# One pool of six PSUM banks for all stages of a two-layer cross-attention kernel, with a new order of work

## The edit

The strings in BANKS now place every stage, `st` and the Gram products (`rd`) too, in any of banks 0 to 5, in both layers. Every claim waits for the reader of its bank's last user; `st` no longer waits for the exponential two chunks before but for that reader, and the two setup projections and the last two items of the tail (`zt2`, `y2`) are in the same bookkeeping. The lists in ORDER are new for all five engines. They hold the same items as before, in another sequence. No instruction's operands change but for the bank.

```diff
 ORDER = {
     "PE": """
-        setup q qx vk vk keys1 q keys1 sc warm sc sc sc sc vk mt warm sc warm warm sc warm sc sc st sc st qx rd rd st q
-        mt st st rd rd rd sc warm sc st sc sc st st sc rd rd st st ot ot rd sc sc rd mt sc sc sc rd vw st st mt vw st rd
...
+        setup qx q vk vk vk keys1 keys1 q warm warm warm warm warm sc sc sc sc sc sc sc mt sc qx sc q sc st st st st rd
+        mt st warm rd rd rd rd sc sc sc sc st st st sc rd rd st st sc ot ot mt rd sc rd sc vw sc sc rd st st st mt rd rd
...
     "SP": """
-        late0 xd xr kd qxd qd xd xd xd mtd kd qd qxd mtd qd mtd kd mtd qxd qxd mtd kd xd xd xd qd mtd mtd kd late1 qd
...
+        xd xd xd late0 xr kd qxd qd kd mtd qd qxd mtd qd mtd qxd mtd kd xd xd xd mtd kd qxd qd mtd mtd xd kd qd mtd qxd
...
 BANKS = {
-    "q": "0110011144551154",
...
     "sc":
-    "1010101010101011001010010101010010100101110101010101001110100010101100011100101005410104104050450105040545140550150010444145050145045010151151404405505045141410",
...
+    "3250154215214015010210433215502320125122545405020331051305235303551023014125152501453435015243242302052540245330531320345123441414415202204531515502453414113523",
...
+    "st":
+    "0101053224031050220104143545310153135023232025251502325212014523402542121531530245343430510303540303232353021430404234053151414023432545240324312523520125335021",
+    "rd": "52413532450231451523131344510345035253453151202531543135321342340421205054314001",
...
 def bank_users():
 
-    plan, last, used = {}, {}, {}
+    plan, used = {}, {}
+    last = {(bank, quadrant): ("keys0", 0, 0) for bank in (2, 4) for quadrant in range(4)}
...
         if what == "rd":
-            users = [("u", k, 4 + (g + k) % 2)] + [("pv", 2, 7)] * (k == 3)
+            users = [("u", k, int(BANKS["rd"][used.get("rd", 0)]))] + [("pv", 2, 7)] * (k == 3)
+            used["rd"] = used.get("rd", 0) + 1
+        elif what == "setup":
+            users = [("setup", bank, bank) for bank in range(2, 6)]
+        elif what == "keys1":
+            users = [("keys1", 2 * k + half, 3 + 2 * half - k) for half in range(2)]
+        elif what in ("zt2", "y2"):
+            users = [(what, 0, 2 if what == "zt2" else 3)]
...
+    if what == "st":
+        return "exp_done", 5 * g + k + 1
...
             def st(g, c):
...
-                if g == 0 and c == 0:
-                    pe.wait_ge(setup_sb, SETUP)
-                need(pe, exp_done, 5 * g + (c - 1))
+                bank = claim_bank(pe, "st", g, c)
                 for n in range(2):
                     pair = 2 * c + n
-                    last = nc.tensor.matmul(ps[:, 2 + (g + c) % 2, n * S:(n + 1) * S],
+                    last = nc.tensor.matmul(ps[:, bank, n * S:(n + 1) * S],
```

More of the change, by code:

```diff
@@ L130 @@
     "PE": """
-        setup q qx vk vk keys1 q keys1 sc warm sc sc sc sc vk mt warm sc warm warm sc warm sc sc st sc st qx rd rd st q
-        mt st st rd rd rd sc warm sc st sc sc st st sc rd rd st st ot ot rd sc sc rd mt sc sc sc rd vw st st mt vw st rd
-        rd rd st st ot ot rd rd zt sc st st sc y sc rd rd sc st sc st st ot ot rd sc mt rd sc sc rd sc sc st st q zt st
-        st y vw rd rd vk ot st rd mt ot rd rd vw zt sc st st y st st sc sc rd sc sc rd rd st ot sc rd mt ot sc rd sc sc
@@ L135 @@
[L135 to L148, removed]
-    "ACT": """
[L150 to L167, removed]
@@ L168 @@
-    "DVE": """
[L169 to L184, removed]
@@ L185 @@
-    "POOL": """
[L186 to L190, removed]
+        setup qx q vk vk vk keys1 keys1 q warm warm warm warm warm sc sc sc sc sc sc sc mt sc qx sc q sc st st st st rd
@@ new lines @@
+        mt st warm rd rd rd rd sc sc sc sc st st st sc rd rd st st sc ot ot mt rd sc rd sc vw sc sc rd st st st mt rd rd
+        rd vw st st ot ot st st rd rd zt sc sc sc sc y rd rd st sc st st sc ot ot sc mt rd rd rd zt st sc q st st sc sc
+        y st rd rd vw vk ot ot st mt rd vw rd rd zt sc sc st st y sc st st sc sc rd rd rd sc mt ot ot st rd rd sc sc sc
+        st q st st zt sc vw qx vk st q mt y rd rd rd st st st ot ot vw rd rd zt st st st sc sc y sc sc sc rd rd vk ot ot
+        q sc sc rd rd mt sc sc sc rd sc sc sc st st vw st zt rd rd st y sc mt ot st ot zt rd rd rd st y sc st st vw rd
@@ new lines @@
+        rd st st sc sc ot ot mt rd rd rd sc sc sc zt st vk st st y st st yr rd rd rd vw mt ot ot zt rd rd vw sc st st y
+        st st sc st rd rd rd sc sc sc vk rd rd ot mt ot q sc sc q sc sc zt sc vw qx vw vw y mt st st sc sc st st rd rd
+        rd st ot ot st rd rd st st sc zt sc sc sc st y st rd rd rd ot ot rd rd mt sc zt sc sc q sc st st y st mt vw rd
+        rd vw vw st st ot ot st zt rd rd rd sc y st sc st sc st sc st sc rd rd rd ot ot mt rd rd sc zt sc sc sc q4 st sc
+        q ot st st y ot mt q st st sc pv pv st st sc zt st st sc sc st sc pv pv y sc sc sc mt pv pv sc ot sc ot vk zt ot
@@ new lines @@
+        st ot st y st st mt pv yr pv zt zt st y sc pv sc st sc st st sc sc st st ot pv pv pv ot mt y sc sc sc sc sc q zt
+        st st mt ot ot st st y zt st pv pv pv qx st st ot st st sc st sc sc sc sc pv pv pv ot y mt sc sc sc zt sc q st
+        sc ot st st ot st pv zt st y y mt q pv pv sc sc st st st st st sc sc sc sc sc ot mt ot sc pv pv pv sc zt sc vk
+        st mt y st ot ot st st st pv pv pv zt st ot st st st ot st sc sc sc sc sc yr y sc mt q sc sc pv pv pv sc sc st
+        st st st st ot zt pv mt ot pv pv y ot ot sc sc st st st st st sc sc pv sc pv zt zt mt sc pv sc sc sc ot y st st
@@ new lines @@
+        ot sc pv st st zt st y pv pv mt y ot ot sc sc sc st st st sc sc st st zt sc sc sc mt sc pv pv pv sc y ot st ot
+        mt st st st st zt pv pv pv st st st st y st ot ot pv pv pv zt ot ot y zt zt2 y yr y2 yr""",
+    "ACT": """
+        setup kh qh iplen qf qxh gram qxf qm km gram gram qf qxm qf kh keys1 qxf qxf keys1 qh km kh mtev qxh qm exp exp
+        exp qxm qh mtev qm exp exp otev1 exp exp exp otev2 exp stat stat exp mtev rsq otev1 exp exp mtev exp ipe km
+        otev2 exp stat exp stat exp kh exp rsq otev1 ztev otev2 exp exp exp ipe mtev stat stat km ztev rsq otev1 exp qh
+        exp exp exp qm otev2 kh ipe stat stat mtev exp rsq gram ztev exp exp otev1 exp exp km otev2 mtev stat stat exp
+        ipe exp kh exp exp rsq ztev otev1 qh qm qxh gram exp mtev qh ipe otev2 qxm qm exp exp stat stat exp rsq ztev
+        otev1 exp exp km exp otev2 ipe stat stat rsq qh mtev kh gram otev1 exp exp exp qm ipe ztev km otev2 mtev exp
+        stat stat exp rsq ztev otev1 exp exp exp ipe otev2 exp exp stat stat mtev rsq kh exp otev1 ztev exp exp exp exp
+        ipe km otev2 mtev stat stat rsq ztev otev1 exp exp exp exp wq1 otev2 exp kh km ipe mtev stat stat qh otev1 qm qh
+        rsq ztev kh qxh mtev exp exp exp exp ipe otev2 exp stat stat exp rsq qm exp exp ztev otev1 exp exp km otev2 ipe
+        stat stat rsq mtev ztev otev1 exp exp qh ipe mtev exp qxm otev2 kh exp stat stat exp ztev rsq km qm otev1 exp
+        exp exp exp exp otev2 ipe stat stat mtev rsq ztev otev1 kh otev2 exp qh stat km qm stat ipe mtev exp exp rsq exp
+        qh exp exp exp ztev otev1 exp exp exp otev2 mtev ipe otev1 otev2 ztev exp exp exp exp mtev otev1 ztev exp qm
+        ztev otev2 exp exp exp exp exp mtev otev1 qh ztev otev2 exp exp mtev qm exp exp exp kh otev1 otev2 ztev qxh exp
+        exp exp exp km exp qxm mtev otev1 ztev otev2 kh exp exp exp km exp qh ztev exp mtev qm kh qh otev2 otev1 exp exp
+        exp exp exp km mtev otev1 ztev otev2 qm mtev exp kh exp exp exp exp otev1 otev2 ztev exp exp exp exp km exp mtev
+        otev1 otev2 qh exp exp exp exp exp ztev qm mtev otev1 otev2 exp exp exp exp exp otev1 ztev ztev mtev otev2 exp
+        exp exp exp exp ztev otev1 mtev otev2 exp exp exp exp exp ztev mtev otev2 otev1 exp mtev exp exp exp exp ztev
+        otev1 exp otev2 exp exp exp exp otev1 otev2 ztev ztev ztev2""",
@@ new lines @@
+    "DVE": """
+        setup kmask kr vprep qr ql qxr vprep kl kmask qxl kr kl qr red red red red red neg red red red red vprep ql qxr
+        red neg qxl qr w w w w w red red red red red w neg w red on on ipa w red red red red wz neg w w ipm w w w wz ipr
+        on on ipa w w red red red red ysb w w red ipm neg red ipr w on on w ipa red red w qr ysb red red w wz ipm w neg
+        ipr on on ipa w wz vprep w w red red ysb red red red w neg w w ipm on on red w ipr red red red ipa red wz qr neg
+        w ipm qxr qr ysb w vprep w w ipr on wz ipa w w on red red red red red ipm ysb w neg ipr w on ipa on red qr red w
+        red red red vprep neg red red w ipm w wz red ipr w w ysb red on ipa w w on w ysb red wz neg ipm w w ipr red on
+        ipa w on w red red red red vprep neg ipm w ipr ysb yrsb w w w wz on on ipa w wz w red red ysb w w ipm w red red
+        red vprep neg w w ipr on on red qr red ipa red red qr red wz neg wz wz qxr ysb ipm red w red ipr w w ipa on w on
+        red red red w neg ysb ipm w red w w ipr ipa on on w w red red red red neg ipm ysb qr ipr w wz wz wz w on ipa on
```

(70 more changed lines are left out.)

## The computation

```python
# layer 0
q, k_t, v_t = heads(x @ W_q), heads(text @ W_k), heads(text @ W_v)       # 60 text rows
probs_t = softmax(einsum('bhsd,bhtd->bhst', q, k_t) * D**-0.5)
text_out = einsum('bhst,bhtd->bhsd', probs_t, v_t)
qsem = l2norm(einsum('bhst,bte->bhse', probs_t, text))                    # its norm needs the Gram matrix text text^T
fused = einsum('bhsd,bhnd->bhsn', q, k_ip) * D**-0.5 + 0.5 * einsum('bhse,bne->bhsn', qsem, l2norm(ip))
ip_out = einsum('bhsn,bhnd->bhsd', softmax(fused) * mask, v_ip)
x = (text_out + ip_out) @ W_out + b_out + x
# layer 1: plain cross-attention over 64 context rows, then @ Wo.T + bo + x
```

## Baseline

| | |
|---|---|
| median of the timed runs | 423.69 us (two runs, 421.98 and 425.4) |
| the profiled execution, its own time | 421.59 us |
| its span in the profile | 419.7 us |
| TensorE busy | 376.9 us (90%) |
| TensorE weight loads | 242.4 us (58%) |
| VectorE busy | 296.0 us (71%) |
| ScalarE busy | 210.2 us (50%) |
| GpSimd busy | 182.8 us (44%) |
| granted TensorE clock, mean | 0.984 |

### One profiled run, no edit

The page is one execution under the profiler, slowest core; times in us unless marked ns, Lnnn a source line. Parts: engine busy times, 40 slices in busy tenths (PEclk is TensorE's granted clock), DMA queues, the critical chain, the costliest instruction groups (busy, mean ns, idle before and its releaser), DMA issues.

```text
span 419.7 us, 13652 instructions
## 1 busy us (share of the span) xinstructions
PE 376.9 (90%) x5184; PEld 242.4 (58%) x5184; DVE 296.0 (71%) x816; ACT 210.2 (50%) x480; POOL 182.8 (44%) x504
## 2 busy tenths in 40 slices
PE   7879989889979989998989989989998999989896
PEld 5345555656735655665655756756665657456563
DVE  1636779795884895695886887999494866767653
ACT  2324443454444623544435646457557667365581
POOL 6101135736656872466546794876222524020000
PEclk9999999999999987999999999999999999998999
DMA  8364404016024122004023013231423414234144
GB/s 211 77 165 123 128 21 131 20 47 172 8 58 110 25 71 74 5 17 118 18 59 90 3 51 98 61 94 41 105 64 86 129 41 118 67 87 105 43 136 120
DMA packets 38668, 33.56 MB, mean 80 GB/s; under 512 B 7545, under 2 KB 35917, under 8 KB 38605
## 3 DMA queue, kind: packets, MB, share of 16 engines
q1 hardware_dynamic: 36589, 31.09, 28.5%
q10 hardware_dynamic: 2016, 1.61, 1.5%
HBM read 5.81 MB, written 2.62 MB: 20 GB/s over the span
## 4 chain that ended last, share of the span: by engine, by line
PE 43%; DVE 21%; SPq 15%; issue 8%; DMA 7%; POOL 3%; ACT 3%; DVEq 0%; ACTq 0%; POOLq 0%
PE ps L670 13%; SPq L653 7%; DVE mx L1272 6%; PE ps L780 5%; PE ps L810 5%; PE ps L852 4%; SPq L643 4%; DVE wt L1237 3%; DMA qs<-qpx 3%; PE ps L886 3%; SPq L634 3%; DMA wqj<-in_WQ 2%; DMA qs<-mt 2%; PE ps L911 2%; PE ps L962 2%
## 5 line engine op out<-in xcount | busy, mean ns | idle before, releaser
L1151 ACT ACTIVATE pt<-ps 128x512 f32<-128x512 f32 x160 | 90.7, 596 | 50.4 <-PE ps L810 49.4
L1272 DVE TENSOR_REDUCE mx<-ps 128x8 f32<-128x480 f32 (+3 forms) x192 | 106.1, 580 | 10.4 <-PE ps L780 10.1
L852 PE MATMUL ps<-pt,gram 64*32 64x256 f32 x1280 | 80.6, 380 | 1.1 <-ACT pt L1151 1.0
L780 PE MATMUL ps<-ks,qs 96*128 96x128 bf16 x640 | 57.8, 223 | 19.9 <-DMA qs<-qpx 7.0
L780 PEld LDWEIGHTS ps<-ks,qs 96*128 96x128 bf16 x640 | 40.6, 99 | 45.9 <-DVE mx L1272 14.0
L858 PE MATMUL ps<-pt,vb 64*32 64x256 f32 x640 | 61.8, 386 | 0.0
L829 PE MATMUL ps<-wt,cst 64*32 64x256 f32 x640 | 60.2, 376 | 0.2 <-DVE wt L1237 0.2
L1237 DVE TENSOR_TENSOR wt<-ps,pt 128x512 f32<-128x512 f32 x80 | 52.8, 680 | 7.5 <-PE ps L852 7.3
L810 PE MATMUL ps<-qs,ks 101*128 101x256 bf16 x320 | 55.0, 276 | 2.3 <-DMA qs<-mt 0.8
L852 PEld LDWEIGHTS ps<-pt,gram 64*32 64x32 f32 x1280 | 37.4, 106 | 16.5 <-issue 3.9
L810 PEld LDWEIGHTS ps<-qs,ks 101*128 101x128 bf16 x320 | 26.0, 98 | 18.5 <-ACT pt L1151 5.7
(11 more groups left out here) (132 smaller groups left out, 704.1 us busy)
## 6 DMA issues: line engine op xcount, KB each, us to landing
qs<-qp SPq DMA_DIRECT2D x90, 128.0 KB, 2.4
ks<-kp SPq DMA_DIRECT2D x96, 80.0 KB, 2.1
qs<-qpx SPq DMA_DIRECT2D x90, 32.0 KB, 1.9
xa<-in_xT SPq DMA_DIRECT2D x8, 160.0 KB, 2.6
out_T<-xa SPq DMA_DIRECT2D x7, 160.0 KB, 2.2
xa<-in_xT SPq DMA_DIRECT2D x8, 96.0 KB, 2.9
out_T<-xa SPq DMA_DIRECT2D x7, 96.0 KB, 2.3
qs<-mt SPq DMA_DIRECT2D x32, 20.0 KB
```

Of the source, the lines that this page charges most:

```text
L780: last = nc.tensor.matmul(ps[:, bank, n * 128:(n + 1) * 128], qs[0:KR, slot, pair, c:c + 128], ks[0:KR, slot, pair, b2, :], start=True, st ...
L852: last = nc.tensor.matmul(ps[T * hh + 32 * m:T * hh + 32 * m + 32, bank, sub * S:(sub + 1) * S], gram[keys_of(hh), g % V_RING, 32 * m:32 * ...
L1151: nc.scalar.activation(pt[:, (5 * g + c) % P_RING, :, :].rearrange("p a b -> p (a b)"), ps[:, 2 + (g + c) % 2, :], ACT.Exp, scale=SCALE).t ...
L1272: nc.vector.tensor_reduce(mx[:, tile, p0:p0 + np_, :], o[:, :, :, 0:nt], AX_X, ALU.max).then_inc(red_done, 1)
```

## Measured

New time over old: 0.933, so faster.

The changed kernel takes 393.98 us (median of 11 runs), the kernel before 422.02 us (10 runs): a ratio of 0.933, 95% interval 0.929 to 0.937. The spans of the profiled executions are 392.8 and 419.7 us, 26.9 us apart, at a mean granted clock of 0.978 and 0.984, so the gain isn't one of the clock. Every median here is over all runs of a kernel; ratios and intervals are of fast runs alone, those within 1.5% of the fastest of the same kernel.

What follows compares the result with a forecast made beforehand. TensorE was taken to bound the kernel, leaving 42.8 us to gain. Bank waits of 6.1 + 2.0 + 1.9 + 3.2 = 13.2 us, a little over half kept, gave 423.7 - 7 = 416.7 us, range 409 to 424 us.

Steps and rivals of the forecast that it cites:

- The premise of the bound: Whole kernel: TensorE is busy 376.9 of 419.7 us, no matmul changes, so only its 42.8 us without work can go.
- The term for bank waits: TensorE's waits for banks: scores behind VectorE's reduction 6.1, L670 2.0, smaller lines 1.9, reading of transposed outputs 3.2; 13.2 us.
- The 14.0 us of weight loads: Weight loads standing for the same VectorE reduction, 14.0 us; taken as partly the same time over again and not added.
- A pool of six banks lets the writer go on: Score chunks held by a bank still being read could use another bank; a little over half of 13.2 us kept.
- such waits for maxima: With TensorE ahead of VectorE (busy 72.8 of 100 us in layer 0), some score waits come back as these.
- the waits for stacked queries: TensorE's 7.0 us for transfers issued by SyncE: not bank waits, and only shifted by the change of order.
- The way to the other side: A late transfer or VectorE result holds TensorE once per group of 32, 0.3 us each, 10 us in all: about 426 us.

## Afterwards

### Why the prediction was wrong

The measured outcome is 28 us (6.7%) less, against a forecast of 7 us and a range that ended at 409.

**The main cause: the pool and the new order work only together.** With four kernels the two parts are told apart:

```
                      banks of before      pool of six banks
order of before         420 to 422 us          418.1 us
new order                 459.6 us         392.6 and 394.0 us
```

(In the corner at the lower left 14 of 611 placements were outside the old banks. The corner at the upper left also has the old claims, in which key-major scores wait for the exponential two chunks before; the other three have the new ones.) The pool alone gives 0.7%, the new order alone costs 9.5%, up to 2.2% of it by a lower granted clock (0.966 against 0.988), and both give 6.7%. The new order puts more chunks directly one behind another (72 score chunks in place of 63, 70 key-major scores in place of 53), so it has to have free banks: one bank less cost 9.7 us. In the old order, when waits for banks fell away, its other waits took most of their place.

**The premise of the bound was wrong: "all that the change can take is the 42.8 us in which TensorE runs nothing".** The gain stayed under 42.8 us, but not all of it came out of them: busy time fell by 11.7 us and idle time by 15.2 us with the same 5184 matmuls. The fall of idle time alone is over twice the 7 us of the forecast. In the stretch of layer 0 from group 2 to group 15 the same work was "busy" for 173.6 us before, 162.8 us after and 177.9 us with the new order on the old banks. The granted clock there was 0.97, 0.98 and 0.95, so of the last figure a part is clock, but between the first two it explains 1.7 us at most. A score chunk that waits for its bank starts 0.66 us after its forerunner in place of 0.24, and only 0.27 of the lost 0.42 us is listed as idle.

The Trainium skill has a rule that bears on it in Perfetto Trace Analysis, section Identifying the Most-Contended Engine: matmul busy time is not a good measure of how close one is to the limit, since matmuls are pipelined; the arithmetic done against the peak and the busy share of the weight loads are to be used instead. The trace agrees as to the weight loads: weight loads took 112.9 of 191.7 us (59%) in that stretch before and 114.4 of 169.0 us (68%) after, so there was room that the busy share of the matmuls (173.6 of 191.7 us, over 90%) hid.

**The term for bank waits was mis-sized: "6.1 + 2.0 + 1.9 + 3.2 = 13.2 us".** By the recorded semaphore times, steps of TensorE's list that waited for a bank took 44.7 us more than undisturbed ones before, and 18.1 us after. The difference of 26.6 us is an estimate by my rule for what ended a wait, and 19 us by a stricter one; the span fell by 26.9 us. The 13.2 us are only what such waits leave as idle time, and just over half of that was expected to be kept. (L670, which the prediction calls the rest product, is a helper through which most projections go; its 2.0 us are read rightly.) The 14.0 us of weight loads that stood for the reduction were left out of the sum as the same time again; they were the better sign, though they too showed a third of it. That such waits were the kind of time that goes was right, but only for the change as a whole.

**"A pool of six banks lets the writer go on" was true and worth little by itself.** With the old lists and the pool, bank waits fell from 44.7 to 20.8 us, and other excess rose from 45.6 to 60.9: key-major scores waited 8.4 us for the transfer of the stacked maxima (0.8 before), the transposes of maxima 4.9 us for them (1.4 before). The prediction named such waits for maxima as what would come back, and kept 7 us; with the pool alone about 3 us were kept, and the trade it described belongs to the old order. A second split of the banks, four shared and two kept for key-major scores, gave the old order 1.4%, not told apart from the 0.7%.

**The new order had no term in the sum, and that was the costliest step.** The prediction says of it only that it "shifts" the waits for stacked queries, which held: they were 7.0 + 1.0 us before and 3.1 + 4.7 us after. But of the 28 us all but some 3 to 6 came only with the new order. The new lists held the other excess at 48.4 us while the bank waits went. In layer 0 the time from the end of a group's last score chunk to its finished maxima fell from 4.6 to 3.1 us (mean of groups 2 to 15), which with the pool alone was 4.8 us. With the new order on old banks it was 2.7 us, so it comes with the order, not with the banks. The way to the other side in the prediction, that the new order delays something 0.3 us per group, isn't seen: apart from one wait of 4.7 us for stacked queries at the start, no wait of TensorE after is longer than 1.9 us.

**What stays open.** Which engine's new list matters most, and whether other strings would serve the old order better, wasn't tried. Nor were the new claims on the old order and the old banks, so the share of the claims in the 0.7% isn't known. The profiled execution with the banks alone started about 4.5 us later than before, 3.8 us of it because the granted clock had fallen to 0.51 from 29 to 39 us; why TensorE stood idle longer ahead of that (3.44 us in place of 2.60) isn't known.

### What to carry to other kernels

Where a queue in program order shares buffers, more buffers and the order of the work are one change: measured one at a time, the first was worth 0.7% here and the second cost 9.5%. A new order should be made for the new buffers, and a forecast must not bound the gain by the idle time of a pipelined engine: compare the step from one item's end to the next with the undisturbed step, or the weight loads' share with the span. Which bank an item gets is of little concern as long as its last reader is done with time to spare (with less slack it cost 6 us here); a rule that takes the bank freed first did as well as the strings of the change (392.6 us).

### What the runs showed of the hardware

Recorded matmul time is elastic: one bf16 score matmul has a mean record of 220 to 224 ns over the kernels, while a chunk of four takes 0.24 us when chunks follow one another, so records overlap nearly fourfold, and by these numbers a wait of up to some 0.15 us per chunk leaves no idle time at all (0.42 us lost, 0.27 listed). The busy sum of the kernel therefore ranged from 365.2 to 389.3 us over kernels with the same matmuls, lowest where TensorE waited least (granted clock 0.978 against 0.959, so a part of that range is clock).

What the lower level of the clock (1.2 GHz) costs shows in one group of eight fp32 projection matmuls: they took 3.60 us at a granted clock of 1.00, and 5.63 us at a mean of 0.64 over them. The ratio of the times is 0.64 too.
